# One multiply of a block quantizer, issued on GpSimd instead of VectorE

### What is the reference?

```
xn = layernorm(x)                                  # x: 16 x 2048 x 1024
q, k = elu(xn Wq^T) + 1, elu(xn Wk^T) + 1;  v = xn Wv^T
s = ((q (k^T v)) / max(q sum(k), 1e-6) + conv3(xn)) Wp^T + bp     # 16 heads
Q(t) = blocks of 16 along the last axis: scale = max|t| / 6, t / scale rounded
       to the grid 0 0.5 1 1.5 2 3 4 6 with its sign, times scale
h = silu(Q(xn) Q(w_gate)^T) * (Q(xn) Q(w_up)^T)    # 2816 wide
g = silu(Q(h) Q(w_down)^T)
out = x + s * g
```

### Which lines change?

In the form of the quantizer that runs on the chip, the product of the absolute values with the block's reciprocal scale is issued on `GV` instead of VectorE, and its cost in the scheduler is `wg`, which is `160 + 2.2 * width` here, instead of `160 + 2.1 * width`. The operation and its operands stay as they are: 128x512 float32 in phase 1 (200 times a core), 128x768 and 128x512 float32 in phase 2 (96 and 32 times).

```diff
                     ("V", lambda e: e.reciprocal(brp, bsc), [bb, rb], [rb]),
-                    ("V",
+                    (GV,
                      lambda e: e.tensor_tensor(qvp.rearrange("p (b k) -> p b k", k=16),
                                                qvp.rearrange("p (b k) -> p b k", k=16),
                                                rs_b, ALU.mult), qb + [rb], qb),
...
-                cst = [wv, wv, 300, 400, 160 + int(2.1 * width), wv, wv, wv, wv, wv]
+                cst = [wv, wv, 300, 400, wg, wv, wv, wv, wv, wv]
```

### What does the profiler show before the change?

How to read it: one execution, slowest core, us unless ns; L and a number is a source line. 1 busy time by engine, 2 the same in 40 slices (tenths; PEclk the granted TensorE clock), 3 DMA queues, 4 the chain that set the end, 5 groups by cost and what they waited for, 6 DMA issues and landing times.

```text
span 3767.2 us, 41193 instructions; the slowest of 8 cores (3754.7 to 3767.2 us)
## 1 busy us (share of the span) xinstructions
PE 2126.4 (56%) x11664; PEld 1093.1 (29%) x11664; DVE 2612.5 (69%) x4691; ACT 942.5 (25%) x1370; POOL 1394.8 (37%) x1103
## 2 busy tenths in 40 slices
PE   0544254425443444217676766677676776767676
PEld 0332133223322222103333333333233333333332
DVE  2888688778886888317666757667576667667675
ACT  1442334233423343111111211111111111111111
POOL 0344334333443344213434333343334333343432
PEclk9766566656666776658888888888888888888888
DMA  5221212121222221441001010011001010100100
GB/s 165 61 69 56 67 61 69 59 69 60 67 62 66 64 70 54 134 151 31 29 26 34 20 34 26 27 33 31 31 26 34 20 34 26 34 26 26 34 12 23
DMA packets 71746, 190.38 MB, mean 51 GB/s; under 512 B 9345, under 2 KB 16305, under 8 KB 71522
## 3 DMA queue, kind: packets, MB, share of 16 engines
q1 hardware_dynamic: 38418, 83.66, 7.1%
q0 software_dynamic: 16976, 57.95, 4.9%
q10 hardware_dynamic: 16128, 46.14, 4.1%
HBM read 127.95 MB, written 59.77 MB: 50 GB/s over the span
## 4 chain that ended last, share of the span: by engine, by line
DVE 31%; PE 22%; issue 21%; DMA 13%; POOL 8%; ACT 3%; DVEq 1%; POOLq 0%; ACTq 0%; SPq 0%
PE psG L885 5%; PE psDown L928 5%; PE psG L880 4%; PE psDown L981 3%; DVE bscale L358 3%; DVE u2am L377 3%; DVE qv L368 3%; DMA qv<-wpT 2%; DVE u2am L380 2%; DVE qv L361 2%; PE psV L666 2%; POOL xhq L396 2%; DMA qv<-x 2%; DVE u2am L373 2%; DVE brs L366 2%
## 5 line engine op out<-in xcount | busy, mean ns | idle before, releaser
L880 PE MATMUL psG<-wgT_q,xqr 128*128 128x512 bf16 (+1 forms) x1792 | 562.4, 392 | 66.1 <-DVE fB L899 46.5
L885 PE MATMUL psG<-wuT_q,xqr 128*128 128x512 bf16 (+1 forms) x1792 | 503.7, 375 | 166.4 <-DVE fA L896 166.3
L393 POOL TENSOR_TENSOR u2am<-u2am,u 128x768 bf16<-128x768 bf16 (+1 forms) x128 | 194.1, 1516 | 927.1 <-DVE u2am L380 927.1
L928 PE MATMUL psDown<-wdT_q,hqloc 128*128 128x512 bf16 x1408 | 381.5, 417 | 42.3 <-ACT hqloc L450 42.0
L893 ACT ACTIVATE fA<-psG 128x512 f32<-128x512 f32 (+1 forms) x224 | 113.2, 505 | 898.7 <-POOL loc L865 398.9
L388 POOL TENSOR_TENSOR u2am<-u2am,wqchunk 128x512 bf16<-128x512 bf16 (+1 forms) x136 | 173.9, 1296 | 355.2 <-DVE u2am L380 348.4
L445 PE MATMUL psT<-ident_b,wqchunk 128*128 128x128 bf16 x528 | 70.8, 305 | 403.1 <-POOL wqchunk L396 387.9
L885 PEld LDWEIGHTS psG<-wuT_q,xqr 128*128 128x128 bf16 x1792 | 189.8, 109 | 347.1 <-issue 226.2
L880 PEld LDWEIGHTS psG<-wgT_q,xqr 128*128 128x128 bf16 x1792 | 194.2, 111 | 264.2 <-issue 177.1
L682 PE MATMUL psV<-xnfm_s,wC 128*128 128x128 bf16 x2048 | 239.8, 243 | 26.4 <-DVE v_tm L671 13.0
L368 DVE TENSOR_TENSOR qv<-qv,brs 128x512 f32<-128x512 f32 (+2 forms) x264 | 222.6, 858 | 15.6 <-DVE brs L366 0.7
(11 more groups left out here) (143 smaller groups left out, 4414.3 us busy)
## 6 DMA issues: line engine op xcount, KB each, us to landing
x_sb<-x ACTq DMA_DIRECT2D x32, 512.0 KB, 3.8
qv<-x ACTq DMA_DIRECT2D x32, 512.0 KB, 3.5
out<-qv SPq DMA_DIRECT2D x64, 256.0 KB, 2.0
wstage<-wg SPq DMA_DIRECT2D x22, 512.0 KB
wstage<-wu SPq DMA_DIRECT2D x22, 512.0 KB
xnfm_d<-xnfm_s POOLq DMA_DIRECT2D x32, 256.0 KB, 2.3
qfm_d<-qfm_s POOLq DMA_DIRECT2D x32, 256.0 KB, 2.3
xqfm_d<-xqfm_s POOLq DMA_DIRECT2D x32, 256.0 KB, 2.3
```

Of the source, the lines that this page charges most:

```text
L393: ops.append((GV, lambda e: e.tensor_tensor(u2p, u2p, sga, ALU.mult), ub2 + [sgb], ub2))
L880: e.matmul(p_[:, 0:w_], xqv[:, k_, :], wgT_q[:, k_, a_:a_ + w_], start=(k_ == 0), stop=(k_ == KC - 1))),
L885: e.matmul(p_[:, 0:w_], xqv[:, k_, :], wuT_q[:, k_, a_:a_ + w_], start=(k_ == 0), stop=(k_ == KC - 1))),
L928: E("T", lambda e, l_=lc, g_=gk, h_=half, q_=hql: e.matmul(psDown[:, h_ * 512:(h_ + 1) * 512], q_[:, l_, :], wdT_q[:, g_, h_ * 512:(h_ + 1 ...
```

### How fast was the old version?

| | |
|---|---|
| time before, median of 2 runs | 3772.75 us (3769.73 to 3775.78) |
| profiled execution, its own time | 3768.76 us |
| its span (slowest core) | 3767.2 us |
| TensorE (PE) busy | 2126.4 us, 56% |
| VectorE (DVE) busy | 2612.5 us, 69% |
| ScalarE (ACT) busy | 942.5 us, 25% |
| GpSimd (POOL) busy | 1394.8 us, 37% |
| chain that ended last | DVE 31%, PE 22%, issue 21%, DMA 13%, POOL 8%, ACT 3% |

### Faster or slower?

The kernel needs nearly the same time, 0.46% more.

The changed kernel takes 3788.39 us (median of 18 runs, 3781.09 to 3804.94) against 3771.08 us before (17 runs): a ratio of 1.0046, with a 95% interval of 1.0034 to 1.0059. It is slower by about 17 us, where 95 were forecast. The result is within 2%, an outcome that had a chance of 0.25; slower by over 2% had 0.66. The profiled execution spans 3779.5 us.

The account below looks back on a forecast made before the run. Phase 2 was taken as bounded by a loop between VectorE and GpSimd, phase 1 as near VectorE's limit; 3773 us plus 95 for phase 2 plus 0 for phase 1 gave 3868 us, range 3780 to 3935 us.

Parts of the forecast that it names:

- a link of a loop between two engines grows: Phase 2 quantization: the product on GpSimd plus two handovers lengthens the VectorE-GpSimd loop, 84 us wide and 27 us narrow.
- The narrow product: Phase 2, 32 narrow segments: 1.17 us on GpSimd plus 0.34 us handovers less 0.68 us on VectorE, 0.83 us each, 27 us.
- little of VectorE's freed time is of use: Phase 2: VectorE's freed slot mostly gets work that already fills its wait on GpSimd; growth 111 us at most, 95 with overlap.
- relief and hold-up cancel: Phase 1: 136 us of products leaving VectorE offset by 234 us on GpSimd and slowed VectorE operations; unchanged within 60 us.

### Why was the prediction right in direction and wrong in size?

**Main cause of the measured outcome.** Phase 1 got 55 us shorter and phase 2 67 us longer. The small loss is the difference of these, and what shortened phase 1 was not in the forecast at all. The change edits an engine and a price that the list scheduler plans with, so it puts all work in a new order. With the old order kept and only the product run on GpSimd, the kernel took 3872.0 us, 101 us more than before: that is what the move itself costs in that order. In the new order with the product left on VectorE it took 3758.6 us, 12 us less than before, and with the product on GpSimd, which is the change, 3788.4 us: in that order the move costs only 30 us. The new order shortens phase 1 from 1663 to 1604 us with the product on VectorE and to 1608 us with GpSimd. In phase 2 it goes the other way: 2022 us before, 2067 us in the new order with the product on VectorE, 2089 us with GpSimd. That the sign of the forecast came out is in part luck: it is the sign of 67 less 55 us, and the forecast had phase 1 at 0, give or take 60.

**Phase 2: a link of a loop between two engines grows. Right, mis-sized.** The forecast was 95 us and the trace shows 67 us. The step was 0.88 us for a wide segment: 1.50 us for GpSimd's product, two handovers of 0.17 us, less 0.96 us for VectorE's. In the old order the wait from the end of the reciprocal to the reader of the product was 1.75 us with GpSimd and 1.17 us with VectorE, so it grew by 0.58 us. Of the 0.30 us too many, 0.21 us are the gaps that VectorE's own dependent steps already have (0.11 us before its product and 0.10 us behind it, which belong to the 1.17 us), and 0.09 us are the handovers, which took 0.15 and 0.10 us instead of 0.17 us each. The narrow product was priced from a phase 1 mean of 1.17 us that contains hold-ups; it took 1.06 us. There the time from the reciprocal's end to the reader grew from 0.91 us (before, 2764.53 to 2765.44) to 1.31 us (after, 2746.88 to 2748.19), by 0.40 us:

```profile
2764.18 0.35 DVE L366 RECIPROCAL brs<-bscale 128x32 f32<-128x32 f32 x1
...
2765.44 0.43 DVE L373 TENSOR_SCALAR u2am<-qv 128x512 bf16<-128x512 f32 x1
```

```profile
2746.53 0.35 DVE L366 RECIPROCAL brs<-bscale 128x32 f32<-128x32 f32 x1
2748.19 0.43 DVE L373 TENSOR_SCALAR u2am<-qv 128x512 bf16<-128x512 f32 x1 [1.31 <-POOL qv L368]
```

96 x 0.58 + 32 x 0.40 = 68 us. Added up over every segment of 31 tiles, this link grew by 66 us with the order kept, where phase 2 grew by 63 us. In the changed kernel it grew by 73 us and phase 2 by 67 us, but by another way than the forecast: 45 of these 67 us are there with the product still on VectorE, as the new order puts gate work (VectorE's products that make the next part of `h`) between product and reader.

**Phase 2: little of VectorE's freed time is of use. Right.** In the new order VectorE does gate work while GpSimd multiplies, and phase 2 is still 2089 us, against 2084 us in the old order where it mostly waits.

**Phase 1: relief and hold-up cancel. Right in the new order, not in the old one, and wrong as a forecast of the phase.** In the new order, moving the product changed phase 1 from 1604 to 1608 us: VectorE's work fell from 1188.0 to 1154.9 us although 132 us of products left it, and its idle time rose from 337.0 to 373.3 us. The other 99 us of the relief went into operations that took longer (the first rounding step of the quantizer from 83 to 123 us over the phase, the scaling of the block maxima from 41 to 60 us, the rest in smaller amounts). In the old order the same move cost 41 us. What failed is the silent step that the order of the work stays: phase 1 was forecast at a change of 0 and got 55 us shorter, and this is the larger part of the miss of 78 us in the whole (95 forecast, 17 measured). The 28 us by which phase 2 was over-priced are the smaller.

**What of the plan does it.** With the product unmoved and only its planned price cut from 1235 to 733 ns for 512 columns (it measures 681 ns), phase 1 took 1616 us. The old plan took VectorE to be loaded with 200 products at 1.8 times their time, and correcting that number alone brings 47 of the 59 us. Why is not shown. A truer price is no sure gain: the same correction made phase 2 longer, from 2022 to 2064 us. Which operations changed places is not settled either: no single wait carries it. Up to the last quantization the new order with the product on VectorE saves 54 us, 34 of idle and 21 of busy time of VectorE, and its longest wait, for GpSimd's last product of a quantization of `xn`, fell by 20 us (93.5 to 73.3 us). The gain lies in all of phase 1, most of it in the first three groups of eight tiles that are planned together: from the copy of v in a group's first tile to that in its last, core 0 took 303, 305, 299 and 286 us before, and 286, 287, 289 and 284 us in the new order with the product on VectorE. The other 12 us of the new order in phase 1 come with planning for GpSimd, and are not explained.

**A tempting reading that fell.** Before and after, VectorE's idle time in phase 1 is the same (370.5 and 373.3 us) and the phase shrinks with its busy time, 51 against 54 us. It was a coincidence: with the same product moved in the old order VectorE was busy for 41 us less and the phase was 41 us longer.

### What carries over to other kernels?

When a list scheduler orders the work, an edit of one operation's engine or price is a new program: build the pair in which the order is held and only the engine changes, and the pair in which only the order changes, before explaining a difference. A product that sits in a loop between two engines costs the difference of the waits from its producer's end to its reader's start on either engine; read both from rows, since an engine's own dependent steps also have gaps. And an operation moved to GpSimd can relieve VectorE by less than its length, where both engines work side by side: with the order kept, 131 us of products left VectorE in phase 1 and its busy time fell by 41 us, while in phase 2, where VectorE waits for the moved product, 132 us left it and its busy time fell by 129 us.

### What did the runs show of the hardware?

With a second product on GpSimd beside each of VectorE's 200 in phase 1, whose result nobody reads, VectorE's same 2387 instructions took 1317.0 instead of 1188.0 us, 0.64 us more for each product, nearly half of the 1.35 us by which GpSimd's busy time grew for each (590.5 to 861.3 us). The hold-up can last over several GpSimd operations. One VectorE step in the kernel before, and GpSimd beside it:

```profile
664.44 4.56 DVE L361 TENSOR_SCALAR fA<-xn_tm 128x512 int32<-128x512 int32 x1 [0.46 <-DVE fA L361]
```

```profile
664.42 2.27 POOL L388 TENSOR_TENSOR u2am<-u2am,wqchunk 128x512 bf16<-128x512 bf16 x2
666.64 2.06 POOL L396 TENSOR_TENSOR wqchunk<-u2am,bscale 128x512 bf16<-128x512 bf16 x2
```

The step took 4.56 us, the time of four GpSimd products in a row (664.42 to 668.70), where the one before it, with GpSimd on no product, took 0.42 us. A second step in that trace, at 813.00 us, took 4.17 us beside four such products. The Trainium skill, "SBUF — State Buffer", section "SBUF: two separate sides", says that VectorE in a two-port mode or with two SBUF inputs and GpSimd take a shared pair of ports as an exclusive lock for a whole instruction, and that the loser blocks. The traces agree in kind: a float32 product of two SBUF tiles on VectorE is held up by the second product beside it (678 to 953 ns on average for 128x512). In length they go further: the 4.56 us are four GpSimd instructions, not one. That the lock is the cause is not shown by a run.
